# Second attention: routed expert rows weighed by ScalarE and added to the residual by two accumulating transfers a batch from GpSimd

## The chip, the cores and the metric
The kernel runs on one core of one Trainium2 chip. The metric is device microseconds of one execution; the time of a kernel is the median of its runs. The profile is of one execution, which has its own time.

## What is computed
Four decoder layers, each a cross attention and a feed-forward block with a residual, over x of 16 batches x 256 tokens x 256 channels; the context has 77 tokens a batch. The first layer has an attention of another kind; the other three, L1, L2 and L3, share one function, and the change is in L2. Ahead of it stands a mixture of experts, L1f, of which each token uses two:

```python
# L1f, routed part, and then L2's attention
x = x + shared(xn) + sum_k coef[token, k] * expert[choice[token, k]](xn)      # k = 0, 1
q = layernorm(x) @ Wq ; s = q k^T + mask ; p = softmax(s) ; x = x + (p v) @ Wo + bo
```

L1f leaves the outputs of its experts in a table in device memory (`slots`), with the row of each token's two choices in `slot_at` and their weights in `coef`. The weighted sum of the two rows (the combine) is left to L2.

## The kernel before
The residual x stays in SBUF as `x_resid`, 128 partitions x 32 tiles x 256 floats; a batch is two tiles. An attention handles one batch a step, and a step works on three batches at once: normalising and queries of batch g = b + 2, scores and softmax of f = b + 1, turning, attending and projecting of b, and the residual add of e = b - 1. The 16 heads of a batch come in four units (two of heads by two of tokens). Each engine has its own order of instructions in a step, written out by hand; the engines meet by semaphores alone.

- VectorE in a step: last correction of the attended values of e (L1132), maximum and shift of unit 0 of f (L1160, L1166), sums of unit 3 of b (L1172, L1177), then for g, in L2 only, the combine (L1195), then the statistics of the layer norm (L810 to L817); maximum of unit 1 of f, residual add of e (L1216), sums of unit 0 of f, normalising of g (L845), units 2 and 3 of f, and the low parts of the queries.
- The combine of a batch waits for its gathers and is four multiply-adds, row = picked * coef + row, two for each of the two tiles; the second choice waits for the first, and the statistics wait for both.
- GpSimd in a step: scaling of unit 3 of b by its inverted sum (L1379, L1381), rstd of g (L823), scaling of unit 0 of f, key diagonal of g (L1358, twice), scaling of unit 1, repeated context of g (L1368, L1370), scaling of unit 2. In L2 four gathers of batch b + 3 (L1390, one for each of two tiles and two choices, 128 rows of 1 KB) stand between these. The rows land in `picked`, which has two buffers, in the part of `w_ffn` that the next stage's weights leave free; a gather waits until the combine of two batches earlier is done.
- ScalarE in a step: high part of the attended values of e (L1302), copies of turned probabilities of b (L1293, L1296), exponentials of f (L1263 for three units; L1270, one head at a time, for unit 1), value placing, copies of the turned input and of the queries of g (L1325, L1338).
- TensorE turns the normalised input of g (L853), multiplies queries, scores (in L2 with two mask matmuls a unit, L991), turns, attends and projects.

VectorE and GpSimd have all of L2's steps written out; TensorE and ScalarE run most of theirs as a loop of two steps. At the stage's entry GpSimd gathers batch 0, TensorE multiplies the first keys, VectorE combines and normalises batch 0, and TensorE multiplies all further keys only after it has turned batch 0 and multiplied its queries.

Of the kernel before, what the change touches and what calls it, by code (L numbers as in the profile page):

```python
# [23 lines left out]
ALU = mybir.AluOpType  # L24
# [63 lines left out]
class Core:  # L88


    def __init__(self, nc, ctx, io):
# [27 lines left out]
        self.picked = self.w_ffn[:, 4608:4608 + 2 * 2 * TB * D].rearrange("p (r i d) -> p r i d", r=2, i=2 * TB)  # L119
        self.picked_in = [self.sem(f"picked_in{i}") for i in range(2)]  # L120

    def sb(self, name, shape, dt, ctx=None):
# [735 lines left out]
def attention(core, name, prefetch):  # L858
# [25 lines left out]
    with ExitStack() as ctx:  # L884
# [3 lines left out]
        def sem(n):  # L888
            return core.sem(f"{name}_{n}", ctx)
# [38 lines left out]

        combined = sem("combined") if combines else None

# [177 lines left out]
        def _(v):  # L1108
# [77 lines left out]

            def combine(b, p):

                v.wait_ge(c.picked_in[p], b * 8 * CH + (2 - p) * 8 * CH)
                for k in range(2):  # L1190
                    for t in range(TB):
                        if k == 1:
                            v.wait_ge(combined, upto(b, CH, t + 1))
                        row = c.x[:, b * TB + t, :]
                        v.scalar_tensor_tensor(row, c.picked[:, p, 2 * t + k, :], c.coef[:, b * TB + t, k:k + 1], row,  # L1195
                                               ALU.mult, ALU.add).then_inc(combined, 1)
                apart(v, c, combined, upto(b, CH))

            def step(b, p):
# [7 lines left out]
                if exists(g):  # L1207
                    if combines:
                        combine(g, p)
                    norm.dve_stats(v, g, p)  # L1210
# [37 lines left out]
        def _(a):  # L1248
# [49 lines left out]
            def keep_o(b, m):  # L1298
                a.wait_ge(o_banked, upto(b, 2, m + 1))
                if second(b, 1):  # L1300
                    a.wait_ge(y_banked, upto(b - 1, 1))
                a.activation(ot[0][:, m, :], c.ps[:, O_BANK, m * S:(m + 1) * S], ACT.Identity,  # L1302
                             bias=bias_col[:, 2, m:m + 1]).then_inc(ot_hi_done, 1)

            def step(b, p):
                f, q, g = b + 1, 1 - p, b + 2
                if exists(b - 1):
                    keep_o(b - 1, 1)
                if exists(b):
                    keep(b, "unit0")  # L1310
# [29 lines left out]
                if exists(f):  # L1340
                    exps(f, q, 3)

            keys_high(0, KC)
            step(-LEAD, 0)
            keys_high(KC, NW)
            a.wait_ge(v64_zero, 2)
            batches(a, step, LEAD - 1, TAIL)

        @block.gpsimd
        def _(g_):  # L1350
# [33 lines left out]
            def gather(b, i):  # L1384
                if not combines or not exists(b):
                    return
                if b >= 2:
                    g_.wait_ge(combined, CH * (b - 1))
                at = bass.IndirectOffsetOnAxis(c.slot_at[:, b, i:i + 1], 0)
                g_.indirect_dma_start(c.picked[:, b % 2, i, :], None, c.slots[:, :], at).then_inc(c.picked_in[b % 2], 16)  # L1390

            def step(b, p):
# [5 lines left out]
                if exists(f):  # L1398
                    scale(f, q, 0)
                if combines:  # L1400
                    gather(b + 3, 0)
                if exists(g):
                    diag(g, p)
                if combines:
                    gather(b + 3, 1)
                if exists(f):
                    scale(f, q, 1)
                if combines:
                    gather(b + 3, 2)
                if exists(g):  # L1410
                    repeat(g, p)
                if combines:
                    gather(b + 3, 3)
                if exists(f):
                    scale(f, q, 2)

            if combines:
                for i in range(CH):
                    gather(0, i)
                for b in range(-LEAD, B + TAIL):  # L1420
                    step(b, b % 2)
            else:
                batches(g_, step, LEAD, TAIL)
# [1482 lines left out]
```

## Time and profile before

| | us |
|---|---|
| median of 3 runs | 2259.92 (2257.19 to 2262.16) |
| profiled execution | 2258.25 |
| its span, first to last instruction | 2256.5 |
| busy in the span: TensorE, VectorE, ScalarE, GpSimd | 1785.9, 1662.7, 1137.7, 974.2 |
| second attention (L2), first statistics to last residual add | 1092.85 to 1421.28 |

Busy shares are means over stages of different kinds, so for this change the rows of the stage itself count. A row of a timeline gives start, length, engine, line, operation and tiles; in brackets stands the idle time of the engine just before, and what ended it.

### The profile page before, as it was taken

Reading aid. Unit: us, or ns where it says so; the run is one execution under the profiler, and the core shown is the slowest. Engines: PE = TensorE matmul, PEld = TensorE weight load, DVE = VectorE, ACT = ScalarE, POOL = GpSimd, SP = SyncE. Lnnn points to the kernel's source line nnn. Section 1 sums busy time; section 2 is a strip of 40 time slices with the busy share of each in tenths; the row PEclk is TensorE's granted clock in tenths of the full one; section 3 lists DMA queues with packets and bytes.
Section 4 is the critical chain, followed back from the end, with each engine's and each line's share of the span. In section 5 each row is a group of like instructions: output and inputs, shape, how many; then the busy total and the mean of one; then the engine's idle time right before and its main releaser. Section 6 shows DMA issues by size and latency. Waiting matters only on the chain. (4 is left out here: it accounts for less than half of the span.)

```text
span 2256.5 us, 41638 instructions
## 1 busy us (share of the span) xinstructions
PE 1785.9 (79%) x12330; PEld 1476.5 (65%) x12330; DVE 1662.7 (74%) x3870; ACT 1137.7 (50%) x2912; POOL 974.2 (43%) x1161
## 2 busy tenths in 40 slices
PE   3999476766988879788587888278888688888999
PEld 1777465654666679688355555178887566657998
DVE  1555799985999868544588888467777599977776
ACT  1333477773666644355355555233333366665555
POOL 0000132322665547300477775467776366642221
PEclk8999689996999989999699999689999899998999
DMA  5000980002000012344200000000000100000000
GB/s 177 1 0 0 335 313 0 0 0 70 1 0 0 0 57 76 104 150 141 74 28 28 27 27 15 19 1 0 0 0 1 38 1 0 0 0 11 19 23 24
DMA packets 90076, 99.42 MB, mean 44 GB/s; under 512 B 6177, under 2 KB 85109, under 8 KB 89973
## 3 DMA queue, kind: packets, MB, share of 16 engines
q1 hardware_dynamic: 83829, 81.38, 10.9%
q0 software_dynamic: 6144, 16.79, 2.3%
q8 instruction: 50, 0.82, 0.2%
q14 instruction: 53, 0.43, 0.1%
HBM read 39.95 MB, written 58.20 MB: 43 GB/s over the span
## 5 line engine op out<-in xcount | busy, mean ns | idle before, releaser
L1379 POOL TENSOR_TENSOR L_prob<-L_raw,L_inv 128x512 f32<-128x512 f32 x192 | 206.2, 1074 | 233.2 <-DVE L_inv L1177 232.6
L1293 ACT ACTIVATE L_pt<-ps 128x512 f32<-128x512 f32 x192 | 114.7, 597 | 150.4 <-PE ps L1014 146.1
L1160 DVE TENSOR_REDUCE L_neg_max<-ps 128x8 f32<-128x616 f32 x192 | 152.4, 794 | 46.7 <-PE ps L998 46.2
L84 PE MATMUL ps<-L3f_xt_hi,L3f_w_hi 128*128 128x256 f32 x512 | 149.4, 292 | 5.5 <-DVE L3f_w_lo L1436 5.5
L2208 ACT ACTIVATE L3f_act<-ps,expert_b 128x256 f32<-128x256 f32 x256 | 107.3, 470 | 91.3 <-PE ps L84 91.3
L1270 ACT ACTIVATE L_raw<-ps,L_neg_max 128x77 f32<-128x77 f32 x384 | 118.6, 337 | 55.6 <-DVE L_neg_max L1160 55.3
L84 PE MATMUL ps<-L3f_xt_lo,L3f_w_hi 128*128 128x256 f32 x512 | 145.5, 284 | 0.0
L84 PE MATMUL ps<-L3f_xt_hi,L3f_w_lo 128*128 128x256 f32 x512 | 145.4, 284 | 0.0
L1390 POOL DMA_INDIRECT w_ffn<-slots,slot_at x64 | 64.3, 1004 | 163.1 <-POOLq L135 152.3
L1014 PE MATMUL ps<-ident,L_prob 128*128 128x128 f32 x768 | 129.0, 292 | 2.5 <-ACT L_pt L1296 2.5
L768 POOL TENSOR_TENSOR L0f_hq<-L0f_h_magic,L0f_magic 128x1024 bf16<-128x1024 f32 x32 | 60.6, 1893 | 143.6 <-ACT L0f_h_magic L715 143.6
L1166 DVE TENSOR_TENSOR L_raw<-ps,L_neg_max 128x616 f32<-128x616 f32 x144 | 115.1, 799 | 7.3
L1263 ACT ACTIVATE L_raw<-L_raw 128x616 f32<-128x616 f32 x144 | 102.8, 714 | 25.2 <-DVE L_raw L1166 25.1
L1033 PE MATMUL ps<-w_att,L_rep 128*104 128x256 f32 (+1 forms) x384 | 97.2, 397 | 22.0 <-ACT L_pt L1293 22.0
L2147 DVE SCALAR_TENSOR_TENSOR L3f_acc<-L3f_act,L3f_gates,L3f_acc 128x512 f32<-128x512 f32 x112 | 84.2, 752 | 39.4 <-ACT L3f_act L2208 37.5
L1172 DVE TENSOR_REDUCE L_total<-L_raw 128x8 f32<-128x616 f32 x144 | 112.8, 784 | 0.5 <-ACT L_raw L1263 0.5
L1014 PEld LDWEIGHTS ps<-ident,L_prob 128*128 128x128 f32 x768 | 82.7, 143 | 39.5 <-issue 36.2
L84 PE MATMUL ps<-L2f_w_gu_hi,L2f_xt_hi 128*128 128x352 f32 x256 | 89.3, 349 | 21.8 <-DVE L2f_xt_lo L2482 14.1
L84 PEld LDWEIGHTS ps<-L3f_xt_hi,L3f_w_hi 128*128 128x128 f32 x512 | 98.8, 193 | 5.8 <-DVE L3f_w_lo L1436 5.8
L998 PE MATMUL ps<-L_k_diag_hi,L_qt_hi 64*128 64x308 f32 x384 | 81.9, 423 | 25.8 <-DVE L_qt_lo L1132 23.5
L84 PEld LDWEIGHTS ps<-L3f_xt_lo,L3f_w_hi 128*128 128x128 f32 x512 | 98.9, 193 | 0.0
L84 PEld LDWEIGHTS ps<-L3f_xt_hi,L3f_w_lo 128*128 128x128 f32 x512 | 98.7, 193 | 0.0
(395 smaller groups left out, 6411.5 us busy)
## 6 DMA issues: line engine op xcount, KB each, us to landing
slots<-zero_rows SPq DMA_DIRECT2D x6, 5760.0 KB, 35.8
w_ffn<-slots SPq DMA_DIRECT2D x39, 256.0 KB, 2.7
slots<-w_ffn SPq DMA_DIRECT2D x39, 256.0 KB, 2.2
x_resid<-in_x SPq DMA_DIRECT2D x1, 4096.0 KB, 17.1
out_x<-x_resid SPq DMA_DIRECT2D x16, 256.0 KB, 2.1
w_ffn<-in_w_t SPq DMA_DIRECT2D x2, 1024.0 KB, 8.9
w_ffn<-in_expert_w SPq DMA_DIRECT2D x2, 1024.0 KB, 6.4
ctx_t<-in_ctx_t SPq DMA_DIRECT2D x1, 1232.0 KB, 5.5
```

Of the source, the lines that this page charges most:

```text
L84: last = pe.matmul(out, lhs[a], rhs[b], start=start and i == 0, stop=stop and i == 2)
L1014: last = pe.transpose(c.ps[:, PT_BANK + n % 2, i * P:(i + 1) * P], prob[:, n, i * P:(i + 1) * P], c.ident[:, :])
L1033: last = pe.matmul(c.ps[0:rows, PT_BANK + 1, part * D:(part + 1) * D], st[:, p, k, :], wv[:, k, :], start=k == 0, stop=k == KC - 1)
L1160: v.tensor_reduce(nm, sc, X_AXIS, ALU.max, negate=True).then_inc(maxed, 1)
L1166: v.tensor_tensor(raw[:, n, :].rearrange("p (q h s) -> p q h s", q=2, s=S2), sc, nm.unsqueeze(3).broadcast_to([P, 2, HC // 2, S2]), ALU.ad ...
L1172: v.tensor_reduce(total[:, p, n, :], raw[:, n, :].rearrange("p (h s) -> p h s", s=S2), X_AXIS, ALU.add).then_inc(summed, 1)
L1263: a.activation(raw[:, n, :], raw[:, n, :], ACT.Exp).then_inc(exped, 1)
L1270: last = a.activation(raw[:, n, h * S2:(h + 1) * S2], c.ps[:, bank, col:col + S2], ACT.Exp, bias=neg_max[:, p, n, h:h + 1], accum_out=tota ...
L1293: a.activation(pt[:, m, :, t * P:(t + 1) * P], c.ps[:, PT_BANK + n % 2, :].rearrange("p (i s) -> p i s", i=NP), ACT.Copy).then_inc(pt_done, 1)
L1379: g_.tensor_tensor(prob[:, n, 0:HC * C64].rearrange("p (h s) -> p h s", s=C64), src[:, :, 0:C64], by.broadcast_to([P, HC, C64]), ALU.mult)
L2147: v.scalar_tensor_tensor(acc[:, p, :, :], act[:, e % 4, :, :], gates[:, p, e:e + 1], acc[:, p, :, :], ALU.mult, ALU.add).then_inc(acc_done, 1)
L2208: a.activation(act[:, e % 4, o, :], c.ps[:, O_BANK + e % 4, o * S:(o + 1) * S], ACT.Gelu, bias=c.expert_b[:, e, o:o + 1]).then_inc(act_don ...
```

## The change
The combine leaves VectorE. ScalarE multiplies the four gathered rows of a tile pair in place by their weights (`weigh`, four activations a batch, one step ahead of the statistics). GpSimd then issues two direct transfers a batch that add into `x_resid` (`add_rows`: first choices of both tiles, then second choices), each 128 partitions x 2 rows of 1 KB from SBUF to SBUF; the second waits until the first has landed. VectorE's statistics wait for the second. Gathers are issued one batch earlier (b + 4 instead of b + 3 in a step, and batch 1 too at the entry) and wait for the adds of two batches earlier. ScalarE's steps in L2 are written out instead of looped.

```diff
--- before.py
+++ after.py
@@ -118,6 +118,7 @@
         self.slot_at, self.coef = sb("slot_at", [P, B, 2 * TB], I32), sb("coef", [P, NT, 2], F32)
         self.picked = self.w_ffn[:, 4608:4608 + 2 * 2 * TB * D].rearrange("p (r i d) -> p r i d", r=2, i=2 * TB)
         self.picked_in = [self.sem(f"picked_in{i}") for i in range(2)]
+        self.added = [self.sem(f"added{i}") for i in range(2)]
 
     def sb(self, name, shape, dt, ctx=None):
         return (ctx or self.ctx).enter_context(self.nc.sbuf_tensor(name, shape, dt))
@@ -926,7 +927,7 @@
         pt_banked, pt_done = sem("pt_banked"), sem("pt_done")
         o_banked, ot_done, y_banked, x_done = sem("o_banked"), sem("ot_done"), sem("y_banked"), sem("x_done")
 
-        combined = sem("combined") if combines else None
+        weighted = sem("weighted") if combines else None
 
         NW = B // BW * KC
         LEAD, TAIL = 2, 1
@@ -1184,18 +1185,6 @@
                 v.tensor_tensor(v13[:, p, :, :].rearrange("p m e -> p (m e)"), c.ps[0:HC * R13, PT_BANK + 1, D:2 * D],
                                 c.mask13[:, :], ALU.mult).then_inc(v13_done, 1)
 
-            def combine(b, p):
-
-                v.wait_ge(c.picked_in[p], b * 8 * CH + (2 - p) * 8 * CH)
-                for k in range(2):
-                    for t in range(TB):
-                        if k == 1:
-                            v.wait_ge(combined, upto(b, CH, t + 1))
-                        row = c.x[:, b * TB + t, :]
-                        v.scalar_tensor_tensor(row, c.picked[:, p, 2 * t + k, :], c.coef[:, b * TB + t, k:k + 1], row,
-                                               ALU.mult, ALU.add).then_inc(combined, 1)
-                apart(v, c, combined, upto(b, CH))
-
             def step(b, p):
                 e, f, q, g = b - 1, b + 1, 1 - p, b + 2
                 if exists(e):
@@ -1206,7 +1195,7 @@
                     sums(b, p, 3)
                 if exists(g):
                     if combines:
-                        combine(g, p)
+                        v.wait_ge(c.added[p], 32 * (b // 2 + 2))
                     norm.dve_stats(v, g, p)
                 if exists(f):
                     max_shift(f, q, 1)
@@ -1302,10 +1291,20 @@
                 a.activation(ot[0][:, m, :], c.ps[:, O_BANK, m * S:(m + 1) * S], ACT.Identity,
                              bias=bias_col[:, 2, m:m + 1]).then_inc(ot_hi_done, 1)
 
+            def weigh(b):
+                a.wait_ge(c.picked_in[b % 2], 16 * CH * (b // 2 + 1))
+                for t in range(TB):
+                    for k in range(2):
+                        row = c.picked[:, b % 2, 2 * t + k, :]
+                        last = a.activation(row, row, ACT.Identity, scale=c.coef[:, b * TB + t, k:k + 1])
+                last.then_inc(weighted, 1)
+
             def step(b, p):
                 f, q, g = b + 1, 1 - p, b + 2
                 if exists(b - 1):
                     keep_o(b - 1, 1)
+                if combines and exists(b + 3):
+                    weigh(b + 3)
                 if exists(b):
                     keep(b, "unit0")
                 if exists(f):
@@ -1340,11 +1339,17 @@
                 if exists(f):
                     exps(f, q, 3)
 
+            if combines:
+                weigh(0)
             keys_high(0, KC)
             step(-LEAD, 0)
             keys_high(KC, NW)
             a.wait_ge(v64_zero, 2)
-            batches(a, step, LEAD - 1, TAIL)
+            if combines:
+                for b in range(1 - LEAD, B + TAIL):
+                    step(b, b % 2)
+            else:
+                batches(a, step, LEAD - 1, TAIL)
 
         @block.gpsimd
         def _(g_):
@@ -1385,9 +1390,20 @@
                 if not combines or not exists(b):
                     return
                 if b >= 2:
-                    g_.wait_ge(combined, CH * (b - 1))
+                    g_.wait_ge(c.added[b % 2], 32 * (b // 2))
                 at = bass.IndirectOffsetOnAxis(c.slot_at[:, b, i:i + 1], 0)
                 g_.indirect_dma_start(c.picked[:, b % 2, i, :], None, c.slots[:, :], at).then_inc(c.picked_in[b % 2], 16)
+
+            def add_rows(b, k):
+
+                if not combines or not exists(b):
+                    return
+                if k == 0:
+                    g_.wait_ge(weighted, b + 1)
+                else:
+                    g_.wait_ge(c.added[b % 2], 32 * (b // 2) + 16)
+                rows = c.picked[:, b % 2, :, :].rearrange("p (t k) d -> p k t d", k=2)[:, k, :, :]
+                g_.dma_start(c.x[:, b * TB:(b + 1) * TB, :], rows, accum_op=ALU.add).then_inc(c.added[b % 2], 16)
 
             def step(b, p):
                 f, q, g = b + 1, 1 - p, b + 2
@@ -1397,26 +1413,28 @@
                     norm.pool_rstd(g_, g, p)
                 if exists(f):
                     scale(f, q, 0)
-                if combines:
-                    gather(b + 3, 0)
+                add_rows(b + 3, 0)
+                gather(b + 4, 0)
                 if exists(g):
                     diag(g, p)
-                if combines:
-                    gather(b + 3, 1)
+                gather(b + 4, 1)
                 if exists(f):
                     scale(f, q, 1)
-                if combines:
-                    gather(b + 3, 2)
+                add_rows(b + 3, 1)
+                gather(b + 4, 2)
                 if exists(g):
                     repeat(g, p)
-                if combines:
-                    gather(b + 3, 3)
+                gather(b + 4, 3)
                 if exists(f):
                     scale(f, q, 2)
 
             if combines:
                 for i in range(CH):
                     gather(0, i)
+                for i in range(CH):
+                    gather(1, i)
+                for k in range(2):
+                    add_rows(0, k)
                 for b in range(-LEAD, B + TAIL):
                     step(b, b % 2)
             else:
```

## Rows read from the trace of the kernel before

**Rows 1.** Windows of twelve steps of L2 and of L3: busy time of engines, clock.
```profile
core 0: us, PE busy (x) PEld busy (x) DVE busy (x) ACT busy (x) POOL busy (x), PEclk, DMA share, GB/s
...
1153.60:1382.80 229.20, 184.25 (x1324) 127.18 (x1323) 195.57 (x386) 120.73 (x384) 164.05 (x205) 0.95 0.09 28
1816.40:1996.50 180.10, 160.01 (x1225) 116.22 (x1226) 167.78 (x337) 121.32 (x384) 111.00 (x157) 1.00 0.00 0
```

**Rows 2.** Windows of two single steps of L2, from residual add to residual add.
```profile
1211.20:1229.60 18.40, 14.86 (x116) 10.38 (x113) 16.18 (x33) 10.01 (x32) 13.58 (x18) 1.00 0.10 29
1229.60:1249.20 19.60, 15.74 (x110) 10.57 (x109) 16.46 (x34) 10.10 (x32) 13.81 (x18) 0.91 0.10 27
```

**Rows 3.** Timeline of VectorE (DVE) in L2, around two combines.
```profile
1224.59 0.20 DVE L1177 RECIPROCAL L_inv<-L_total 128x8 f32<-128x8 f32 x1
1225.39 2.18 DVE L1195 SCALAR_TENSOR_TENSOR x_resid<-w_ffn,coef,x_resid 128x256 f32<-128x256 f32 x4 [0.60 <-DMA w_ffn<-slots,slot_at]
1227.71 0.75 DVE L810 BATCH_NORM_STATS2 L_ln_stats<-x_resid 128x6 f32<-128x256 f32 x2
...
1231.15 1.43 DVE L845 TENSOR_SCALAR L_ln_xn<-x_resid,L_ln_mean_var,L_ln_rstd 128x256 f32<-128x256 f32 x2
...
1236.84 0.80 DVE L1160 TENSOR_REDUCE L_neg_max<-ps 128x8 f32<-128x616 f32 x1 [1.72 <-PE ps L998]
...
1244.48 0.20 DVE L1177 RECIPROCAL L_inv<-L_total 128x8 f32<-128x8 f32 x1
1244.60 2.53 DVE L1195 SCALAR_TENSOR_TENSOR x_resid<-w_ffn,coef,x_resid 128x256 f32<-128x256 f32 x4
1247.27 0.75 DVE L810 BATCH_NORM_STATS2 L_ln_stats<-x_resid 128x6 f32<-128x256 f32 x2
```

**Rows 4.** Timeline of GpSimd (POOL) in L2, in the same stretch.
```profile
1222.60 0.97 POOL L1390 DMA_INDIRECT w_ffn<-slots,slot_at  x1 [0.16 <-issue]
...
1229.08 0.73 POOL L823 TENSOR_TENSOR L_ln_rstd<-L_ln_var_eps,neg_half 128x2 f32<-128x2 f32 x1 [2.58 <-DVE L_ln_var_eps L817]
1231.31 1.12 POOL L1379 TENSOR_TENSOR L_prob<-L_raw,L_inv 128x512 f32<-128x512 f32 x1 [1.51 <-DVE L_inv L1177]
...
1232.97 1.04 POOL L1390 DMA_INDIRECT w_ffn<-slots,slot_at  x1 [0.17 <-issue]
...
1239.17 0.99 POOL L1390 DMA_INDIRECT w_ffn<-slots,slot_at  x1 [0.16 <-issue]
```

**Rows 5.** Timeline of ScalarE (ACT) in L2, around the place of the new activations.
```profile
1239.13 0.84 ACT L1338 ACTIVATE L_qt_hi<-ps,L_bias_col 128x256 fp32r<-128x256 f32 x2 [0.85 <-PE ps L84]
...
1240.47 0.47 ACT L1302 ACTIVATE L_ot_hi<-ps,L_bias_col 128x256 fp32r<-128x256 f32 x1
1242.78 0.60 ACT L1293 ACTIVATE L_pt<-ps 128x512 f32<-128x512 f32 x1 [1.84 <-PE ps L1014]
```

**Rows 6.** The gathers' line: duration ns min/median/max, first and last start us.
```profile
L1390 POOL DMA_INDIRECT w_ffn<-slots,slot_at x64: 942/989/1450, 1080.8 to 1375.8; - x64
```

**Rows 7.** DMA queues from 1211.2 to 1249.2: packets, MB, share of 16 engines.
```profile
q0 software_dynamic: 384, 1.05, 9.6%
```

**Rows 8.** Timeline of VectorE at L2's entry and at its last statistics.
```profile
1091.03 1.67 DVE L1195 SCALAR_TENSOR_TENSOR x_resid<-w_ffn,coef,x_resid 128x256 f32<-128x256 f32 x4 [5.33 <-DMA w_ffn<-slots,slot_at]
1092.85 0.75 DVE L810 BATCH_NORM_STATS2 L_ln_stats<-x_resid 128x6 f32<-128x256 f32 x2
...
1094.98 0.73 DVE L845 TENSOR_SCALAR L_ln_xn<-x_resid,L_ln_mean_var,L_ln_rstd 128x256 f32<-128x256 f32 x2 [0.85 <-POOL L_ln_rstd L823]
...
1114.21 0.75 DVE L810 BATCH_NORM_STATS2 L_ln_stats<-x_resid 128x6 f32<-128x256 f32 x2
...
1380.90 0.75 DVE L810 BATCH_NORM_STATS2 L_ln_stats<-x_resid 128x6 f32<-128x256 f32 x2
```

**Rows 9.** Timeline of GpSimd at L2's entry: first and last of four gathers.
```profile
1080.82 0.99 POOL L1390 DMA_INDIRECT w_ffn<-slots,slot_at  x1 [152.27 <-POOLq L135]
...
1085.13 0.94 POOL L1390 DMA_INDIRECT w_ffn<-slots,slot_at  x1 [0.30 <-issue]
```

## The prediction

> **What bounds the kernel now.** I read the stage views first, then one step of the second attention engine by engine, then its entry. The page's chain covers 9% of the span and does not reach this stage, so the bound comes from timelines. The same code runs three times, and only the second attention (L2) combines and masks: twelve of its steps take 229.2 us and the same twelve of the third (L3) 180.1, 19.1 against 15.0 a step [rows 1]. In L2 two step lengths alternate, 18.4 and 19.6, with VectorE busy 16.2 and 16.5 and GpSimd 13.6 and 13.8 [rows 2]. VectorE's idle time is small and named, GpSimd waits for VectorE twice a step, 2.58 and 1.51 us [rows 4], so VectorE sets the pace. The step of 19.6 is longer because VectorE waits 1.72 us for the last scores of a batch [rows 3], and only there does TensorE's granted clock fall, to a mean of 0.91 [rows 2].
>
> **What the change takes off VectorE.** From the end of the reciprocal to the statistics lie 1227.71 - 1224.79 = 2.92 us in the short step (a wait of 0.60 for the gather, four multiply-adds in 2.18, a wait for their end) and 1247.27 - 1244.68 = 2.59 in the long one [rows 3]. Without them the steps are 18.4 - 2.9 = 15.5 and 19.6 - 2.6 = 17.0, mean 16.2. The 15.5 lies half a microsecond above the third attention's 15.0, which has no mask matmuls: it fits. Nothing else moves on VectorE but the place of its wait: it now waits for the second adding transfer. Behind that wait in its queue are the statistics, the second maximum, the residual add and the sums of the first unit, for which GpSimd's rstd, its first scaling and ScalarE's narrow exponentials wait.
>
> **What ScalarE gets.** Four activations of 128x256 a batch. Two of that shape take 0.84 us and one 0.47 [rows 5], so four take 0.47 + 3 x 0.37 = 1.6. They stand behind the activation at 1240.47 and ahead of the copy at 1242.78, where ScalarE now idles 1.84 us [rows 5]. I cost them at nothing in a steady step: that idle time hides them. With the cover gone the copy would come up to 1.6 us late and the exponentials of the next scores behind it. Their input was gathered a step earlier, so that wait is empty. ScalarE's loop written out costs nothing either: VectorE and GpSimd are written out in this stage already, and no idle time of theirs in these rows is a fetch.
>
> **What GpSimd gets.** Two issues a batch, ahead of the first gather and behind the second scaling, each with a wait (for ScalarE; for the first transfer's landing). Queued behind them are gathers, the key diagonal and scalings. No row shows a direct or an adding transfer from GpSimd. Nearest is a gather's issue: 0.99 us median, with 0.16 ahead of it [rows 4, 6]. Below: 0.99. Above: 1.98, since each add moves 256 rows of 1 KB where a gather moves 128. I take x = 1.3, nearer the gather: it has no index list to read, and part of the 0.99 will be fixed. GpSimd then works 13.7 (mean of the two steps) + 4 x 0.16 + 2 x (1.3 + 0.16) = 17.3 us a step. So GpSimd, 4 to 5 us idle now, passes VectorE.
>
> **How late an add lands.** From the end of the fourth gather's issue (1223.57) to VectorE's start on it (1225.39) are 1.82 us [rows 3, 4]. The software queue's packets took 9.6% of 38 us for 8 gathers, 0.46 us each on each of 16 DMA engines [rows 7]. Twice the bytes at that rate gives the lower bound, L = 1.82 + 0.46 = 2.28. Reading the target too doubles the bytes again: 2.28 + 0.92 = 3.2, which I take. The upper bound is the slowest gather here: at the entry, beside weight loads, 1086.07 to 1091.03 = 4.96 [rows 8, 9].
>
> The Trainium skill (DMA: Bandwidth & Descriptors, Anatomy of one DMA) puts such a transfer at about 2.0 us plus bytes at 436 GB/s, and says that many descriptors can be emitted before their cost shows. By it 256 KB would be done 2.6 us after issue, an estimate; the gather of half that takes 2.8 here, issue and use included, so the trace is slower than the rule. With the rule the sum would be that of the fast rival below.
>
> **The new loop.** VectorE now waits for GpSimd's work: scaling of unit 0, add 1, gather, diagonal, gather, scaling, add 2, landing, statistics, maximum, residual, sums, and back to the scaling. From rows: scaling start 1231.31 to the third gather 1239.17 is 7.86 [rows 4]; the adds put in x + (x + 0.16); then L; from the statistics' start 1227.71 to the scaling's 1231.31 are 3.60 [rows 3, 4]. In sum 11.6 + 2x + L = 11.6 + 2.6 + 3.2 = 17.4. Loop and GpSimd's work nearly tie, and where they wait in turn a little is lost: I take 17.5 a step, 1.5 below 19.05.
>
> **Sum.** Statistics of batch 1 start at 1114.21, those of batch 15 at 1380.90: 14 intervals, 266.7 us [rows 8]. After: 13 x 17.5, and one without gathers in GpSimd's queue at VectorE's 16.2, is 243.7: -23.0. From batch 0 to 1 VectorE loses its four multiply-adds, 1.8 as at batch 0 (1092.85 - 1091.03): -1.8. The end of the stage has neither combines nor adds: 0.
> The entry gets longer. Now: gather landed, 1.8 us of VectorE, statistics. After: gather landed, ScalarE 1.6, then two adds in a row that nothing hides, each 0.16 + 1.3 + 3.2: 1.6 + 9.3 = 10.9, so +9.1. TensorE's first transpose and the keys of all later batches wait for it. The eight gathers issued first end at about 1091.3 (four took from 1080.8 to 1086.1) and delay nothing.
> -23.0 - 1.8 + 9.1 = -15.7. The profiled execution took 2258.25 us (2256.5 span and 1.75 around it), the runs' median is 2259.92, 1.7 above. 2258.25 - 15.7 + 1.7 = 2244.
>
> **Rivals.**
> *Cheap adds* (x = 0.99, L = 2.28). GpSimd needs 16.7, the loop 15.9, VectorE's long step still 17.0: 16.8 a step. 13 x 16.8 + 16.2 - 266.7 = -32.1; entry +6.6; first interval -1.8: -27.3, or 2233. For it: the gather's issue is the same kind of work. Against it: twice the rows, and a target to read. The skill's rule above would lead here.
> *Dear issue* (x = 1.98, L = 3.2). The loop takes 18.8: 13 x 18.8 + 16.2 - 266.7 = -6.1, entry +10.5, -1.8: +2.6, or 2263, the same within what can be told. It is also the case in which the change does not do what it says: what VectorE gives up, GpSimd pays.
> *Late landing*, on the other side. The second add's landing stands on the loop and VectorE waits in its queue: with L = 4.96 and x = 1.3 the loop takes 19.2. 13 x 19.2 + 16.2 - 266.7 = -0.9; entry +12.6; -1.8: +9.9, or 2270. It decides from L = 4.2 on, as each microsecond of L costs 13 + 2 and the gain is 15.7. For it: 4.96 was seen, and accumulating is no plain copy. Against it: that gather had weight loads beside it and 1.82 is the steady figure. With x = 1.98 as well 20.5 a step and 2289.
> *Port lock.* The two normalising instructions of VectorE take 1.43 us in a step, beside GpSimd's scaling, against 0.73 at the entry where GpSimd runs no tensor work [rows 3, 8]: they keep each other out. Should an add's issue wait for such a pair, 0.73 a step is lost: 13 x 0.73 = 9.5, or 2254. Against it: the pair ends at 1232.58 and the add would start at 1232.97. The Trainium skill (SBUF — State Buffer, SBUF: two separate sides) says that GpSimd cannot write descriptors while VectorE holds the shared port pair; no gather here shows it, the longest in a steady step being 1.04.
>
> **Chances.** Forecast 0.43, cheap adds 0.19, port lock 0.04: faster 0.66. Dear issue, the same, 0.12. Late landing 0.22, slower. About 0.2% (4.5 us) is what a measurement can tell from no change. The forecast's own range is 2236 to 2254. The range asked for reaches from the cheap case, a little below it, to the late landing: 2229 to 2272; outside lie both bounds together.
>
> **What would show it.** No L1195 on VectorE. ScalarE's four activations inside the idle time ahead of the copy L1293. GpSimd's two direct issues at 1.3 us each, and GpSimd busy some 17 us of a step. VectorE idle ahead of the statistics, put down to a transfer into x_resid. Steps of 17.5 in L2. First statistics some 9 us later. TensorE's clock fall may go or stay: at 17.5 it costs nothing. Wrong it is if the issue passes 1.8 us or the landing 4.2, or if ScalarE's copy L1293 comes late by more than 0.3.

## The result, and the profile after

The changed kernel takes 2270.65 us (median of 6 runs, 2265.07 to 2272.98) against 2258.56 for the kernel before beside it (6 runs, 2252.3 to 2262.16): a ratio of 1.005, 95% interval 1.0031 to 1.0068. It is slower, by 12.1 us, where 15.7 us less were forecast.

VectorE did lose its combine. The windows answer to [rows 1, 2]: twelve steps of the second attention, then two single ones. Columns as there.

```profile
core 0: us, PE busy (x) PEld busy (x) DVE busy (x) ACT busy (x) POOL busy (x), PEclk, DMA share, GB/s
1162.81:1394.44 231.63, 190.41 (x1322) 131.45 (x1322) 176.03 (x338) 136.70 (x434) 189.39 (x225) 0.92 0.28 53
1222.26:1241.09 18.83, 16.20 (x110) 11.19 (x110) 14.52 (x30) 10.77 (x36) 16.32 (x20) 0.91 0.29 56
1241.09:1260.23 19.14, 16.08 (x110) 11.04 (x110) 14.37 (x29) 11.02 (x36) 15.97 (x20) 0.91 0.29 55
```

VectorE's busy time fell by 19.5 us over twelve steps (195.57 to 176.03), and still the twelve steps take 231.6 us instead of 229.2. No engine is full in these windows, so a wait sets the pace. The list of waits of nearly the same stretch (1160 to 1392) names it (who waited, for whom: us in all, times, longest):

```profile
ACT w_ffn L1299 <- DMA w_ffn<-slots,slot_at: 57.0, 12, 6.3
DVE L_neg_max L1161 <- PE ps L999: 40.4, 36, 3.5
PEld ps L1022 <- ACT L_pt L1282: 28.3, 12, 3.9
POOL L_prob L1384 <- DVE L_inv L1178: 27.7, 15, 2.5
PE ps L1022 <- ACT L_pt L1282: 25.5, 12, 3.7
...
DVE L_ln_stats L811 <- DMA x_resid<-w_ffn: 0.5, 1, 0.5
```

ScalarE's new line, L1299, waits for the gathers 12 times, 4.75 us on average. The next lines are its echo: TensorE waits for the copies L1282 that stand behind it in ScalarE's queue, and VectorE waits for TensorE's scores. For the adding transfers VectorE waits next to nothing (the last line). One step of it: ScalarE's timeline first (compare [rows 5]), then TensorE's row whose end the copy L1282 needs, then GpSimd's:

```profile
1234.62 0.47 ACT L1291 ACTIVATE L_ot_hi<-ps,L_bias_col 128x256 fp32r<-128x256 f32 x1
1239.54 1.70 ACT L1299 ACTIVATE w_ffn<-w_ffn,coef 128x256 f32<-128x256 f32 x4 [4.44 <-DMA w_ffn<-slots,slot_at]
1241.15 0.57 ACT L1282 ACTIVATE L_pt<-ps 128x512 f32<-128x512 f32 x1
```

```profile
1236.15 0.65 PE L1015 MATMUL ps<-ident,L_prob 128*128 128x128 f32 x4
```

```profile
1233.09 1.37 POOL L1406 DMA_DIRECT2D x_resid<-w_ffn  x1
...
1236.71 0.99 POOL L1395 DMA_INDIRECT w_ffn<-slots,slot_at  x1 [0.16 <-issue]
```

ScalarE is at its weighing at 1235.1. The last of the four gathers that it weighs is only issued at 1236.71, late in GpSimd's step, and has landed at 1239.54. The copy behind the weighing could have started at 1236.80, when TensorE's turning was done, and starts at 1241.15, 4.35 us late. GpSimd's instructions do belong to the step before; the two engines are simply not in the same place of their steps at the same moment.

TensorE's granted clock is one more candidate. It is a mean of time at 2.4 GHz and at 1.2, 0.92 of full over these twelve steps and 0.95 in [rows 1]. In single windows from residual add to residual add, the changed kernel's steps with gathers take 18.64 to 19.29 us at 0.99 to 1.00, 18.83 to 19.82 at 0.91, and 19.65 to 20.49 at 0.83 to 0.84. So some of the length goes with the clock, but the steps without a fall are long too.

The adding transfers themselves came as costed. Their line, with duration ns min/median/max, and the time from issue to landing:

```profile
L1406 POOL DMA_DIRECT2D x_resid<-w_ffn x32: 1211/1351/1787, 1096.2 to 1385.5; - x32
...
DMA to landing us min/median/max: 3.8/4.0/4.5
```

The entry, GpSimd's timeline and then VectorE's (compare [rows 8, 9]):

```profile
1084.03 1.00 POOL L1395 DMA_INDIRECT w_ffn<-slots,slot_at  x1 [152.97 <-POOLq L136]
...
1096.16 1.35 POOL L1406 DMA_DIRECT2D x_resid<-w_ffn  x1 [1.83 <-ACT w_ffn L1299]
1100.41 1.23 POOL L1406 DMA_DIRECT2D x_resid<-w_ffn  x1 [2.90 <-DMA x_resid<-w_ffn]
```

```profile
1104.24 0.75 DVE L811 BATCH_NORM_STATS2 L_ln_stats<-x_resid 128x6 f32<-128x256 f32 x2 [6.97 <-DMA x_resid<-w_ffn]
1123.61 0.74 DVE L811 BATCH_NORM_STATS2 L_ln_stats<-x_resid 128x6 f32<-128x256 f32 x2
1392.58 0.71 DVE L811 BATCH_NORM_STATS2 L_ln_stats<-x_resid 128x6 f32<-128x256 f32 x2
```

First gather to first statistics: 20.2 us instead of 12.0 (+8.2). First to second statistics: 19.4 instead of 21.4 (-2.0). The 14 intervals from there to the last statistics: 269.0 instead of 266.7 (+2.3). To the last statistics that is +8.5, to the last residual add +7.1. The two profiled executions differ by 14.4 us; the rest lies outside the stage, 3.2 us ahead of the first gather and 4.0 behind the last residual add, in stages that the change does not touch, and single executions differ there by some microseconds. How much of the medians' 12.1 lies there is not shown. For the experiments I therefore give, beside the median, the time of the stage in the profiled execution, from the start of its first gather to the start of its last residual add.

| kernel | median us | ratio, 95% interval | stage us | first gather to first statistics | statistics 1 to 15 |
|---|---|---|---|---|---|
| before | 2258.56 | | 339.8 | 12.0 | 266.7 |
| after | 2270.65 | 1.0050, 1.0031 to 1.0068 | 346.9 | 20.2 | 269.0 |
| three buffers | 2250.31 | 0.9965, 0.9950 to 0.9979 | 332.8 | 22.7 | 252.4 |
| weighing later | 2250.19 | 0.9971, 0.9955 to 0.9987 | 332.6 | 20.3 | 253.8 |
| no combine (work left out) | 2215.36 | 0.9796, 0.9769 to 0.9823 | 295.1 | 10.3 | 226.7 |
| entry by VectorE | 2262.26 | 1.0021, 1.0011 to 1.0031 | 342.4 | 12.2 | 271.3 |
| three buffers + entry | 2245.78 | 0.9949, 0.9931 to 0.9967 | 326.4 | 12.2 | 250.8 |
| three buffers + form | 2249.34 | 0.9965, 0.9951 to 0.9978 | 333.0 | 22.8 | 252.5 |
| three buffers + entry + form | 2244.62 | 0.9948, 0.9931 to 0.9965 | 324.8 | 12.2 | 250.8 |
| before + form | 2258.33 | 1.0005, 0.9990 to 1.0020 | 339.5 | 11.8 | 268.2 |
| epsilon on GpSimd | 2234.37 | 0.9895, 0.9872 to 0.9918 | 312.4 | 12.1 | 239.3 |
| second add earlier | 2238.75 | 0.9923, 0.9900 to 0.9947 | 318.6 | 12.0 | 246.1 |
| both of these | 2229.58 | 0.9884, 0.9861 to 0.9906 | 315.6 | 12.2 | 239.9 |
| no adds (work left out) | 2211.60 | 0.9795, 0.9764 to 0.9826 | 292.2 | 12.1 | 218.2 |

Each ratio is to the kernel before on the same chip. The rows come from several chips, on which the kernel before took 2256.12 to 2258.56 us, so a difference of two medians of this table can be off by some 2 us.

### The profile page after: what moved, and what is told of

Read it like the earlier page. It is cut to its first block and busy times, and to the rows that moved or that the text cites. A ratio compares the mean times of both kernels' runs of the same rounds, so it can differ in the third digit from the quotient of the medians.

```text
span 2270.9 us, 41493 instructions
## 1 busy us (share of the span) xinstructions
PE 1797.0 (79%) x12330; PEld 1485.4 (65%) x12330; DVE 1636.8 (72%) x3806; ACT 1159.1 (51%) x2976; POOL 1013.4 (45%) x1193
## 5 line engine op out<-in xcount | busy, mean ns | idle before, releaser
L1282 ACT ACTIVATE L_pt<-ps 128x512 f32<-128x512 f32 x192 | 114.1, 594 | 117.6 <-PE ps L1015 113.6
L1034 PE MATMUL ps<-w_att,L_rep 128*104 128x256 f32 (+1 forms) x384 | 112.2, 443 | 23.1 <-ACT L_pt L1282 23.1
L1173 DVE TENSOR_REDUCE L_total<-L_raw 128x8 f32<-128x616 f32 x144 | 113.0, 785 | 10.4 <-ACT L_raw L1252 10.2
L1252 ACT ACTIVATE L_raw<-L_raw 128x616 f32<-128x616 f32 x144 | 102.6, 712 | 17.4 <-DVE L_raw L1167 17.3
L1034 PEld LDWEIGHTS ps<-w_att,L_rep 128*104 128x104 f32 (+1 forms) x384 | 74.6, 205 | 50.2 <-ACT L_pt L1282 27.8
## 6 DMA issues: line engine op xcount, KB each, us to landing
x_resid<-in_x SPq DMA_DIRECT2D x1, 4096.0 KB, 17.4
```

The source lines that it names most:

```text
L1034: last = pe.matmul(c.ps[0:rows, PT_BANK + 1, part * D:(part + 1) * D], st[:, p, k, :], wv[:, k, :], start=k == 0, stop=k == KC - 1)
L1173: v.tensor_reduce(total[:, p, n, :], raw[:, n, :].rearrange("p (h s) -> p h s", s=S2), X_AXIS, ALU.add).then_inc(summed, 1)
L1252: a.activation(raw[:, n, :], raw[:, n, :], ACT.Exp).then_inc(exped, 1)
L1282: a.activation(pt[:, m, :, t * P:(t + 1) * P], c.ps[:, PT_BANK + n % 2, :].rearrange("p (i s) -> p i s", i=NP), ACT.Copy).then_inc(pt_done, 1)
```

## The experiments

The theory after the result: what costs the time is ScalarE's wait for the fourth gather, not the adding transfers. The rivals: the transfers' issue or landing is too dear for the loop, or ScalarE's 1.7 us of extra work is not hidden, or the entry takes it all.

**A third buffer for the picked rows** lets the gathers run one batch further ahead. At the entry the gathers of batch 2 are issued between the two adds.

```diff
-        self.picked = ...rearrange("p (r i d) -> p r i d", r=2, i=2 * TB)
+        self.picked = ...rearrange("p (r i d) -> p r i d", r=3, i=2 * TB)
...
-                gather(b + 4, 0)
+                gather(b + 5, 0)
...
                 for k in range(2):
                     add_rows(0, k)
+                    for i in range(CH if k == 0 else 0):
+                        gather(2, i)
```

> The changed kernel with three buffers for gathered rows, so that rows are gathered two steps ahead of ScalarE's weighing instead of one; all instructions of a steady step and their order stay. Theory (the wait): in a step of the changed kernel ScalarE stands 4.4 us in front of its weighing for the landing of the fourth gather, with the copy of turned unit 0, exponentials and the value placing queued behind it, and this gives back what VectorE saved. Then that wait goes to nothing, and the step falls from 19.2 to the loop through the adds, 7.9 + 2 x 1.35 + 0.16 + 3.0 + 3.6 = 17.4: 14 intervals x 1.8 = 25 us less, 2246 +- 5. Rival (GpSimd): its adds, busy time and landings pace the step whatever ScalarE waits for: no change, 2266 to 2274. Rival (ScalarE's work): the 1.7 us of new activations by themselves come late in front of the copy: the wait goes, but the step stays above 18.3, 2257 or more.

2250.31 us, 20 less than the change as made (14 in the stage of the profiled executions), with its transfers, their issue and ScalarE's work unchanged. ScalarE's timeline has no wait ahead of the weighing, and the copy behind it waits 0.17 us for TensorE:

```profile
1242.36 0.47 ACT L1291 ACTIVATE L_ot_hi<-ps,L_bias_col 128x256 fp32r<-128x256 f32 x1
1242.71 1.70 ACT L1299 ACTIVATE w_ffn<-w_ffn,coef 128x256 f32<-128x256 f32 x4
1244.59 0.60 ACT L1282 ACTIVATE L_pt<-ps 128x512 f32<-128x512 f32 x1 [0.17 <-PE ps L1015]
```

So the wait was the loss, and the work alone is hidden as forecast: in all twelve steps the copy waits for TensorE, 0.09 to 0.17 us, and never for the weighing. But the step is 18.44 us and not the 17.4 of the expectation or the 17.5 of the forecast, and that at either clock (windows of two steps, columns as above):

```profile
1214.67:1233.08 18.41, 14.54 (x102) 9.78 (x101) 15.51 (x29) 11.70 (x36) 16.10 (x20) 0.91 0.30 57
1233.08:1251.54 18.46, 16.05 (x123) 11.16 (x122) 15.81 (x30) 11.68 (x36) 16.15 (x20) 1.00 0.30 57
```

The rest shows in VectorE's and GpSimd's timelines of this kernel:

```profile
1247.82 0.75 DVE L811 BATCH_NORM_STATS2 L_ln_stats<-x_resid 128x6 f32<-128x256 f32 x2 [1.25 <-DMA x_resid<-w_ffn]
1248.49 0.41 DVE L814 BATCH_NORM_AGGREGATE L_ln_mean_var<-L_ln_stats 128x2 f32<-128x6 f32 x2
1248.94 1.98 DVE L818 TENSOR_SCALAR L_ln_var_eps<-L_ln_mean_var 128x2 f32<-128x2 f32 x1
```

```profile
1234.77 1.12 POOL L1384 TENSOR_TENSOR L_prob<-L_raw,L_inv 128x512 f32<-128x512 f32 x1 [1.35 <-DVE L_inv L1178]
...
1243.85 1.37 POOL L1406 DMA_DIRECT2D x_resid<-w_ffn  x1
...
1248.48 1.08 POOL L1384 TENSOR_TENSOR L_prob<-L_raw,L_inv 128x512 f32<-128x512 f32 x1
1249.48 0.39 POOL L1386 TENSOR_TENSOR L_prob<-L_raw,L_inv 128x104 f32<-128x104 f32 x1
1249.81 1.06 POOL L1384 TENSOR_TENSOR L_prob<-L_raw,L_inv 128x512 f32<-128x512 f32 x1
...
1253.23 1.12 POOL L1384 TENSOR_TENSOR L_prob<-L_raw,L_inv 128x512 f32<-128x512 f32 x1 [1.35 <-DVE L_inv L1178]
```

The loop can be read off: from the scaling at 1234.77 to the end of the second add's issue at 1245.22 are 10.45 us; to the statistics at 1247.82, 2.60; back to the scaling at 1253.23, 5.41. In sum 18.46. This is a step in which VectorE waits for the add; it does so 7 times in the stretch from 1150 to 1390, 9.1 us in all, and in the other steps it comes to its statistics later by itself. The last leg was forecast at 3.60. What is longer in it is L818, which adds epsilon to 2 numbers in each partition: 1.98 us here. Its line (duration ns min/median/max) in this kernel, and in the kernel without the combine below, where it is L817:

```profile
L818 DVE TENSOR_SCALAR L_ln_var_eps<-L_ln_mean_var x13: 168/1845/1976, 1157.7 to 1375.2; 128x2 f32<-128x2 f32 x13
L817 DVE TENSOR_SCALAR L_ln_var_eps<-L_ln_mean_var x12: 168/169/170, 1159.3 to 1338.4; 128x2 f32<-128x2 f32 x12
```

**The weighing one place later** in ScalarE's step, behind the copies of unit 1 and of the first tail, with two buffers as in the change:

```diff
                 if exists(b - 1):
                     keep_o(b - 1, 1)
-                if combines and exists(b + 3):
-                    weigh(b + 3)
...
                     keep(b, "unit1")
                     keep(b, "tail0")
+                if combines and exists(b + 3):
+                    weigh(b + 3)
                 if exists(f):
                     exps(f, q, 1)
```

> The changed kernel with ScalarE's four weighing activations of a step moved behind the copies of turned unit 1 and its tail, ahead of the exponentials of unit 1; two buffers as before. Theory (the wait): the fourth gather has landed by then, or nearly (some 4.4 us after ScalarE first could take it), so the wait falls under 1 us a step; the exponentials of unit 1 come up to 1.5 us late but have slack on VectorE; steps of 17.4 to 18.2, 2246 to 2257. Rival (GpSimd): no change, or slower since the first add waits for a later weighing: 2268 to 2276.

2250.19 us: the same gain from another edit to the same wait (14 us in the stage, too), which is down from 57.0 us to 10.8 (list of ScalarE's waits):

```profile
ACT w_ffn L1299 <- DMA w_ffn<-slots,slot_at: 10.8, 9, 1.7
```

Its steady step is 18.44 us too, above the 17.4 to 18.2 expected and the same as with no wait at all, so the remaining wait is off the loop.

**No combine at all**, from the kernel before, to measure what VectorE's part was worth:

```diff
-                for k in range(2):
-                    for t in range(TB):
...
+                v.sem_inc(combined, CH)
```

> The kernel before, with VectorE's four multiply-adds a batch left out (its wait for the gathers stays; the routed experts' rows are not added, so that part of the computation is missing). It measures a term of the prediction: without them VectorE's steps were put at 15.5 and 17.0, mean 16.2, so 14 x 2.85 + 1.8 + 1.8 = 43 us less than before, 2216 +- 6. If the stage had another bound at 17 or more, 2230 or more.

2215.36 us, and a mean step of 16.19, the forecast's 16.2. So VectorE's part was worth 43 us in all, before the cost of what the change puts in its place.

**The first batch combined by VectorE**, everything else as in the change (the counts that the semaphores wait for follow, and are left out here):

```diff
                     if combines:
-                        v.wait_ge(c.added[p], 32 * (b // 2 + 2))
+                        if g == 0:
+                            combine(0, 0)
+                        else:
+                            v.wait_ge(c.added[p], 32 * (g // 2 + 1 - (g % 2 == 0)))
...
-            if combines:
-                weigh(0)
...
-                for k in range(2):
-                    add_rows(0, k)
```

> The changed kernel, with batch 0 alone combined by VectorE's four multiply-adds as in the kernel before; all other batches by ScalarE and the adds. It prices the entry: in the changed kernel the first statistics start 11.4 us later than before. If the two exposed adds and the weighing are the whole of it, the first statistics come back to about 1093 us, steps stay at 19.2, and the time falls by 10 to 11.5, to about 2260. If the late start were hidden further on, the time falls by less than 5.

2262.26 us, 8.4 less than the change, short of the 10 to 11.5 expected; first gather to first statistics is 12.2 us again, 8.0 less. The expectation took 11.4 us for the entry's price, but 3.2 of them are the later first gather of that execution. In the stage 4.5 us are gained: the 14 intervals behind the entry take 2.3 us more in this execution, and its last part 1.3. With the third buffer and this edit together:

> Three picked buffers, as in the three-buffer kernel (2250.3 us), and the first batch's rows weighed and added by VectorE, as in the kernel that changed the entry alone (8.4 us below the change as made). Theory: the two losses lie in different stretches, so both edits add up: 2250.3 - 8.4 = 2242. Rival: the three-buffer kernel already gathers batch 2 between the two adding transfers of the entry, and whatever waits at the entry is then the gathers; then 2248 to 2250.

2245.78, between theory and rival. Of the entry's gain about half is left: twelve gathers are now issued in a row at the entry, and GpSimd's first rstd waits behind them (VectorE's L846 idles 2.75 us for it at 1096.29, where it idled 0.85 in the kernel with the entry's edit alone).

**What holds L818?** My theory was that its form does. So it was written with two inputs in place of one and a constant, with the same value, in three kernels:

```diff
-        v.tensor_scalar(self.ve[:, p, :], self.mv[:, p, :, 1], LN_EPS, None, ALU.add)
+        v.scalar_tensor_tensor(self.ve[:, p, :], self.mv[:, p, :, 1], LN_EPS, self.mv[:, p, :, 1],
+                               ALU.add, ALU.max)
```

> The three-buffer kernel (2250.3 us, 18.44 us a step), with the 128x2 addition of epsilon to the variance (L818) written as a scalar_tensor_tensor with two inputs, (var + eps) max var, in place of a tensor_scalar. Its value is the same. Theory: that tensor_scalar, 0.17 us alone and 1.9 us here, is kept waiting by GpSimd's tensor operations that follow each other without a gap, and another form is not: it then takes under 0.3 us, RECIPROCAL L1178 comes 1.7 us earlier, GpSimd's idle 1.35 us in front of its scaling closes, and the step falls to GpSimd's own 17.1 us: 13 steps x 1.35 = 17.5 us less, 2233. Rival: what holds it is a late semaphore or the write behind it, not its form: it stays at 1.8 us or more, 2250. Second rival: the hold passes to the next tensor_scalar, the pair at L846, 1.43 us for two now: then it takes over 2 us and the time is 2245 to 2250.

> All three edits together: three picked buffers, the first batch by VectorE, the epsilon addition in the two-input form. Theory: 2250.3 - 8.4 - 17.5 = 2224, with a step of 17.1 us. Rivals: 2242 if the form changes nothing, 2233 if the entry's edit is worth nothing here.

> Control: the kernel before with the two-input form of the epsilon addition alone. There the tensor_scalar takes 0.17 us in every step of the second attention, beside no packed GpSimd. Theory: no change, 2255 to 2261. Rival: the form costs or gains something by itself, as over 0.2 us in each of the kernel's norms, or by other stages where it is held too: outside that.

2249.34, 2244.62 and 2258.33 us: no change in any. The theory of the form fell; the two-input form is held just as long:

```profile
L818 DVE SCALAR_TENSOR_TENSOR L_ln_var_eps<-L_ln_mean_var x13: 160/1854/1970, 1157.2 to 1375.4; 128x2 f32<-128x2 f32 x13
```

That left open whether the hold costs anything and whether GpSimd's work beside it is its cause. Two edits to the kernel with three buffers and the entry by VectorE, one that takes the instruction off VectorE and one that has the second add issued earlier, and both together:

```diff
+        if self.g_eps:
+            return
         v.wait_ge(self.stats_done, upto(b, self.PER, 2 * TB))
...
+        if self.g_eps:
+            g.tensor_scalar(self.ve[:, p, :], self.mv[:, p, :, 1], LN_EPS, None, ALU.add).then_inc(self.ve_done, 1)
+            g.wait_ge(self.ve_done, upto(b, 1))
         g.tensor_tensor(self.rstd[:, p, :], self.ve[:, p, :], self.c.neg_half[:, :], ALU.pow)...
```

```diff
                 gather(b + 5, 1)
+                add_rows(b + 3, 1)
                 if exists(f):
                     scale(f, q, 1)
-                add_rows(b + 3, 1)
```

> Three buffers and the first batch by VectorE (2245.8 us, 18.44 us a step), and the addition of epsilon moved from VectorE to GpSimd, which adds it just ahead of its own rstd instruction: VectorE then has no 1.85 us instruction there. Theory: the hold is a price of the loop; RECIPROCAL L1178 comes 1.8 us earlier, GpSimd's idle 1.35 us ahead of its scaling goes, its new instruction costs 0.2 to 0.7: the step is 17.3 to 17.8, and 11 such steps take 7 to 12 us less: 2234 to 2239. Rival: VectorE is held at its next instruction instead and nothing comes earlier: 2246 to 2250.

> Three buffers and the first batch by VectorE (2245.8 us, 18.44 us a step), with GpSimd's second adding transfer issued ahead of the scaling of unit 1 instead of behind it, 1.4 us earlier. Theory: VectorE's wait of 1.25 us for that transfer, ahead of its statistics, is on the loop (scaling, two transfers, statistics, scaling): it closes, the step falls to 17.2, and 11 steps take 13 us less: 2232. Rival: the transfer is not on the loop, or what it lets start earlier (the 128x2 instruction) is held until the same moment by GpSimd's scalings: the step stays at 18.4 and the time at 2246. Second rival: the scaling that is now 1.4 us later makes TensorE late: over 2250.

> Both of the edits above: epsilon added by GpSimd and the second adding transfer ahead of the scaling of unit 1. Theory: GpSimd has no idle time left and sets the step by itself, 17.1 us and the new instruction, 17.3 to 17.8: 2234 to 2238, no better than the better of the two edits alone. Rival: both gains add: 2222 or less.

With epsilon on GpSimd: 2234.37 us, 11.4 below the kernel that it was made from, and GpSimd goes from the rstd to its scaling without a gap:

```profile
1238.43 0.26 POOL L828 TENSOR_SCALAR L_ln_var_eps<-L_ln_mean_var 128x2 f32<-128x2 f32 x1
1238.78 0.73 POOL L830 TENSOR_TENSOR L_ln_rstd<-L_ln_var_eps,neg_half 128x2 f32<-128x2 f32 x1
1239.49 1.04 POOL L1404 TENSOR_TENSOR L_prob<-L_raw,L_inv 128x512 f32<-128x512 f32 x1
```

So the hold was on the loop, and no instruction of VectorE takes its place: the next one that meets GpSimd's scalings, the normalising pair, takes 1.52 us for its two where it took 1.43. (Against the runs of before beside each, the gain is 10.2 us; in the stage 14.0.) With the second add earlier: 2238.75, a smaller gain than expected, since L818 is still there and is held in 7 of 13 steps, now for up to 2.9 us:

```profile
L818 DVE TENSOR_SCALAR L_ln_var_eps<-L_ln_mean_var x13: 169/1606/2916, 1150.0 to 1362.1; 128x2 f32<-128x2 f32 x13
```

Both together: 2229.58 us, below the 2234 to 2238 expected, the lowest median of this study and 1.2% below the kernel before; its interval overlaps with that of epsilon on GpSimd alone. Its steps take 17.3 to 17.4 us in nearly all of the stretch, GpSimd busy 16.43 of it, and only gaps at the issues are left to GpSimd (window of one step; then the only wait for an add's landing in its list of waits from 1150 to 1330, where VectorE has none):

```profile
1211.91:1229.24 17.33, 14.53 (x110) 10.20 (x110) 13.87 (x29) 11.59 (x37) 16.43 (x21) 1.00 0.31 61
```

```profile
POOL x_resid L1428 <- DMA x_resid<-w_ffn: 0.4, 1, 0.4
```

Over the stage the two edits do not add up (315.6 us against 312.4 with epsilon alone), as expected of an engine without idle time. By these profiles the 4.8 us between the two medians lie outside it: this program's first gather starts at 1074.5 in its profile and at 1081.3 in the other's, in stages that neither edit touches. Why stays open.

**Without the adding transfers**, from the kernel with three buffers and the entry by VectorE:

```diff
-                g_.dma_start(c.x[:, b * TB:(b + 1) * TB, :], rows, accum_op=ALU.add).then_inc(c.added[b % 3], 16)
+                g_.sem_inc(c.added[b % 3], 16)
```

> Three buffers and the first batch by VectorE (2245.8 us), without the adding transfers: their semaphores are counted up by GpSimd and nothing is added, so the rows of the experts are gathered and weighed but left out of the residual from batch 1 on. Theory: GpSimd's 17.1 us a step lose two issues of 1.35 us, it is no longer the bound, and the step falls to about VectorE's 16.2 us: 11 steps x 2.2 = 24 us less, 2222. Rival: the transfers cost nothing and the step stays at 18.4. ScalarE still weighs: if its work were the bound, the step would not reach 16.5.

2211.60 us. The step is 15.54, less than the 16.2 expected, since VectorE's wait for the gather is gone too (9.0 us in 12 in the kernel without the combine) and L818 is back to a median of 0.17. ScalarE's four activations are all there: they fit into a step of 15.5. This run takes away the issues and the landings together. That it is GpSimd's two issues a batch, and not the landings, that keep the kernel with both edits at 17.3 follows from that kernel's waits above, where the landings cost 0.4 us in all.

```profile
1211.37:1226.91 15.54, 14.32 (x110) 10.22 (x110) 13.94 (x29) 11.45 (x37) 13.44 (x18) 1.00 0.11 34
```

## Why the prediction was wrong

**The step that failed** is in "What ScalarE gets": "Their input was gathered a step earlier, so that wait is empty." It set ScalarE's part at nothing. The input is gathered a step earlier in GpSimd's order of steps, but GpSimd issues the last gather behind its replication, late in its step, and ScalarE weighs early in its own, which begins before that. The wait is 4.75 us a step, and the order of the issue could have been read in [rows 4, 5]: the third gather of a step is issued at 1239.17 with the fourth still behind it, the activation in front of the weighing's place runs at 1240.47, and from issue to use a gather takes 2.8 us. The copies behind the weighing then come late, with TensorE's and VectorE's work behind them. Two different edits to this wait gave 20 us each by the medians, 14 in the stage. The text named the sign to look for, the copy late by more than 0.3 us, and this is what happened: it was 4.35 us late in the step shown.

**What held.** VectorE without the combine: 16.2 forecast, 16.19 measured. The cost of ScalarE's work: hidden, with 1.70 us for the 1.6. Issue x: 1.35 for 1.3. GpSimd's work in a step: 17.3, and the step that GpSimd alone sets is 17.33, with one short instruction more. Landing L: 4.0 from the start of the issue, so 2.65 from its end, for 3.2, inside the bounds. Entry: +8.2 in the trace, 8.0 back by experiment, for +9.1. First interval: -2.0 for -1.8. That a fall of TensorE's clock costs nothing held for the three-buffer kernel, where steps at 0.91 and at 1.00 are equally long; in the changed kernel the two longest steps, 20.22 and 20.49, are those at 0.83.

By the Trainium skill (DMA: Bandwidth & Descriptors, Anatomy of one DMA) such a transfer would take 2.6 us, an estimate from its 2.0 us and 436 GB/s. It counts dispatch and the making of descriptors in, and counted so, from the start of the issue, 4.0 us were measured: the trace is slower. Only the part behind the issue, 2.65 us, is of that size.

**The second error** would have shown even without the first. The loop was put at 17.4 us; with the wait gone it is 18.46. Its first leg and its landing were right or better (10.45, 2.60), but the leg back was taken from a kernel in which GpSimd idles while VectorE does its statistics. In the packed GpSimd, L818 runs beside the scalings and takes 1.8 us more. If the hold is a lock between the two engines, which no run separates from other causes, this is the rival "port lock" in kind, but at another instruction than the one that I looked at, and its price was sought at the issue of an add. With the instruction on GpSimd the 14 intervals come to 239.3, and the forecast had 243.7. In the three-buffer kernel they came to 252.4 - 266.7 = -14.3, of -23.0.

**The rivals.** "Late landing" named 2270, and the time is 2270.65, but that is chance; the reason is another: the landing is 2.65 us, far from the 4.2 from which that rival decides, and VectorE waits for an add only once, 0.5 us, in the whole stretch of the list of waits. "Dear issue" is ruled out by 1.35 us, where it needs 1.98, and "cheap adds" by the same figure, where it needs 0.99. Where the forecast gain went: the combine was worth 43 us by the kernel without it, and the changed kernel lies 55 above that one. By the medians ScalarE's wait took 20 of these; with it gone the entry took 4.5, then the held instruction 11. In the stage alone the three are 14.1, 6.4 and 14.0. GpSimd's own issue time is what is left (the kernel with both edits lies 18 us above the one without adds, 2229.58 against 2211.60).

## What to carry to other kernels

A wait that a "step earlier" is meant to empty has to be read on the clock: put the issue time of the last producer, its landing, and the moment when the consumer's queue gets there side by side, since engines that share step numbers are not in phase. An engine that is filled up can change what runs beside it, as L818 here: take the legs of a loop from a stretch in which the neighbour is as busy as it will be. When work goes to an engine that had 5 us free, look next at what its own queue order then delays; here three buffers, the first batch left where it was, epsilon moved and one issue exchanged turned +12 us into -27.

## What the runs showed of the hardware

An instruction of VectorE on 128x2 elements (L818) takes 0.17 us beside an idle GpSimd and 1.85 us (median in the three-buffer kernel; up to 2.9 with the second add earlier) beside GpSimd's tensor instructions that follow each other closely; the two-input form is held as long as the one-input form (1.85). The statistics are not: in the changed kernel a pair takes 0.71 us at 1238.75, beside GpSimd's scalings from 1238.73 on, and 0.75 at the entry without them. The addition of L818 moved to GpSimd takes 0.26 us. The Trainium skill (SBUF — State Buffer, SBUF: two separate sides) lists two kinds of VectorE instruction as kept out by one of GpSimd: those in a two-port mode, and those with two SBUF inputs where GpSimd's reads SBUF. The second kind is the rewritten form, and the trace agrees: it is held. Whether the one-input form ran in a two-port mode no row tells. The section says that the lock is held for one instruction; here the release comes at 1250.92, when GpSimd's instructions of 1248.48, 1249.48 and 1249.81 are through, so the hold outlasted more than one. That it is this lock, and not another resource that the two engines share, no run here separates.

An adding transfer of 256 KB between two places of SBUF, issued by GpSimd, costs GpSimd 1.35 us and is done 4.0 us after the issue begins, 3.8 to 4.5 over all 32.
